# Later squares, paired value matmuls, mixing one tile behind and separate buffers for the last block in a transformer layer

## The edit

- The squares and sums of the later query rows stand later in the list, with wider gaps; the fill of that stretch goes at 3.0 columns a unit instead of 2.75.
- In a segment with no fill, two PVs and their sums go before the second pair of QKs and two after it, instead of four before.
- The "t" jobs write four buffers instead of two, and DVE mixes tile ch - 1 after it has prepared tile ch; a job "td" mixes the last.
- The last block's weights go to room of their own, in part in the keys' place once these are read, and its last four residual tiles to four more buffers. Stores have a semaphore for each row tile, and the last three weight loads are issued when the stores of the block before have landed.
- The last block's scaling of the attention output goes from GpSimd to DVE.
- The rotary tables and the first key and query weights are loaded when all 16 row tiles have come (tables before: after 12).

```diff
--- before.py
+++ after.py
@@ -114,10 +114,6 @@
                 8: [("n", "k", 2 * g + 1), ("sq", "q0", g)],
                 11: [("n", "q0", g)], 13: [("nd", g)]}
 
-    def row_guard(nt):
-        return {2: [("sq", "q", 2 * nt)], 4: [("n", "q", 2 * nt), ("sq", "q", 2 * nt + 1)],
-                6: [("n", "q", 2 * nt + 1)], 8: [("nd", NQD + nt - 1)]}
-
     start += quad(0) + weave(quad(1), guard(0))
     for g in range(2, NQD):
         extra = guard(g - 1)
@@ -127,24 +123,26 @@
     extra[4] = [("ch", NQD - 2)]
     extra[16] = [("ch", NQD - 1)]
     first += weave([("v", tt, 1) for tt in range(NTC)], extra)
+    items = {}
     for nt in range(1, NNT):
-        items = []
+        items[nt] = []
         for qd in range(NQD):
             it = ITEMS.index(("q", qd, nt))
-            items += [("e", it), ("o", it)]
-        extra = row_guard(nt - 1) if nt > 1 else {}
-        if nt > 2:
-            extra[7] = [("ch", NQD + nt - 3)]
-        first += weave(items, extra)
-    first += [("gap", 3.0), ("sq", "q", 6), ("gap", 1.0), ("n", "q", 6), ("sq", "q", 7),
-              ("gap", 1.0), ("n", "q", 7), ("ch", NQD + 1), ("nd", NQD + 2), ("ffn",)]
+            items[nt] += [("e", it), ("o", it)]
+    first += items[1]
+    first += weave(items[2], {5: [("sq", "q", 2)], 7: [("n", "q", 2), ("sq", "q", 3)]})
+    first += weave(items[3], {1: [("n", "q", 3)], 2: [("nd", NQD)], 5: [("sq", "q", 4)],
+                              7: [("n", "q", 4), ("sq", "q", 5)]})
+    first += [("gap", 2.0), ("n", "q", 5), ("ch", NQD), ("nd", NQD + 1),
+              ("gap", 6.0), ("sq", "q", 6), ("gap", 2.0), ("n", "q", 6), ("sq", "q", 7),
+              ("gap", 2.0), ("n", "q", 7), ("ch", NQD + 1), ("nd", NQD + 2), ("ffn",)]
 
     def ffn(j, gaps):
         jobs = [("wo", j, h, tt) for h in range(2) for tt in range(4)]
         jobs += [("gap", 3.0 * gaps), ("ln2", j), ("gap", 4.0 * gaps)]
         if j == 0:
             jobs.append(("ch", NQD + 2))
-        jobs += [("t", j, ch) for ch in range(NCH)]
+        jobs += [("t", j, ch) for ch in range(NCH)] + [("td", j)]
         jobs += [("gap", 2.0 * gaps)]
         jobs += [("k", j, dm) for dm in range(NCH)]
         jobs += [("gap", 2.0 * gaps)]
@@ -171,7 +169,7 @@
 
     if job[0] == "t":
         return 1.0
-    return 2.75 if job[0] in ("v", "e", "o", "n") else 3.0
+    return 3.0 if job[0] in ("v", "e", "o", "n") else 3.0
 
 
 def _advance(now, job):
@@ -286,10 +284,15 @@
     XR = A("XR", [128, 4096], BF16, offset=155648)
     Y = A("Y", [128, 4096], F32, offset=163840)
     YTB = [A(f"YTB{i}", [128, 520], F32, offset=180224 + 2080 * i) for i in range(2)]
+    YTB += [A(f"YTB{i}", [128, 520], F32, offset=188480 + 2080 * (i - 2)) for i in range(2, 4)]
     TMIX = [A(f"TMIX{i}", [128, 512], F32, offset=184384 + 2048 * i) for i in range(2)]
     GATE = [A(f"GATE{i}", [128, 512], F32, offset=188480 + 2048 * i) for i in range(2)]
     GV = [A(f"GV{i}", [128, 512], F32, offset=192576 + 2048 * i) for i in range(2)]
     XRES = [A(f"XRES{i}", [128, 512], F32, offset=196672 + 2048 * i) for i in range(4)]
+
+    WL = [A(f"WL{i}", [128, 4096], BF16, offset=65536 + 8192 * i) for i in range(4)]
+    XRES += [A(f"XRES{i}", [128, 512], F32, offset=147456 + 2048 * (i - 4))
+             for i in range(4, 8)]
 
     OST = A("OST", [128, 512], F32, offset=204864)
     RCP = A("RCP", [128, 256], F32, offset=206912)
@@ -334,7 +337,13 @@
             return WVB[:, 512 * cc:512 * cc + 512]
         return cs(QT, cc, 3)
 
+
+    LAST_LOADS = {26: (WL[0], 416), 27: (WL[1], 448), 28: (WL[2], 480), 29: (WF[2], 0),
+                  30: (WF[3], 0), 31: (WL[3], NU)}
+
     def weight_tile(i):
+        if i in LAST_LOADS:
+            return LAST_LOADS[i][0]
         return WO[i] if i < 2 else WF[i % 4]
 
     def ytile(tt, h=None):
@@ -362,8 +371,9 @@
         s_nout, s_nin = sem("normout"), sem("normin")
         s_wo = [sem(f"wo_in{h}") for h in range(2)]
         s_wf = [sem(f"wf_in{i}") for i in range(4)]
-        s_xr = [sem(f"xres{i}") for i in range(4)]
-        s_out = sem("outdma")
+        s_xr = [sem(f"xres{i}") for i in range(8)]
+        s_wl = {i: sem(f"wl_in{i}") for i in range(26, 32)}
+        s_out = [sem(f"outdma{tt}") for tt in range(4)]
 
         l_st, l_mv, l_ve, l_rs, l_nm = (
             sem("l_st"), sem("l_mv"), sem("l_ve"), sem("l_rs"), sem("l_nm"))
@@ -418,21 +428,22 @@
             for dst, src in ((GAMC, gam_h), (MURC, mur_h), (MUKC, muk_h)):
                 y.dma_start(out=dst[:], in_=src[:]).then_inc(s_const, 16)
             y.dma_start(out=IDF[:], in_=idf_h[:]).then_inc(s_idf, 16)
-            y.wait_ge(s_x[11], 16)
+            y.wait_ge(s_x[15], 16)
             for nt in range(NNT):
                 y.dma_start(out=TAB[nt][:], in_=tab_h[nt]).then_inc(s_tab[nt], 16)
 
             def load_residual(i):
                 j, h, tt = i // 8, i % 8 // 4, i % 4
                 row = 512 * j + 128 * tt
-                y.dma_start(out=XRES[i % 4][:],
+                b = i - 24 if i >= 28 else i % 4
+                y.dma_start(out=XRES[b][:],
                             in_=xres_h[row:row + 128, 512 * h:512 * h + 512]
-                            ).then_inc(s_xr[i % 4], 16)
+                            ).then_inc(s_xr[b], 16)
 
             def store(j, tt):
                 row = 512 * j + 128 * tt
                 y.wait_ge(d_ap, 8 * j + 4 + tt + 1)
-                y.dma_start(out=out_h[row:row + 128, :], in_=ytile(tt)).then_inc(s_out, 16)
+                y.dma_start(out=out_h[row:row + 128, :], in_=ytile(tt)).then_inc(s_out[tt], 16)
 
             def on(job):
                 kind = job[0]
@@ -469,9 +480,13 @@
                         load_residual(i)
                 elif kind == "wo":
                     i = INDEX[job]
-                    if i + 4 < 8 * NNT:
+                    if i + 4 < 28:
                         y.wait_ge(o_ev, i + 1)
                         load_residual(i + 4)
+                elif kind == "r" and job[1:] == (NNT - 2, 0, 0):
+                    y.wait_ge(k_mm, 8 * (NNT - 1))
+                    for i in range(28, 32):
+                        load_residual(i)
                 elif kind == "w" and job[2] == 1 and job[3] >= 2:
                     store(job[1], job[3] - 2)
                 elif kind == "ln3":
@@ -480,7 +495,8 @@
 
             for job in START + DURING + AFTER:
                 on(job)
-            y.wait_ge(s_out, 16 * NTC)
+            for tt in range(4):
+                y.wait_ge(s_out[tt], 16 * NNT)
 
 
         @block.gpsimd
@@ -496,6 +512,12 @@
             def load_wf(i):
                 src = (wo_h, wo_h, wkf_h, wkf_h, wr_h, wvf_h, wr_h, wvf_h)[i % 8]
                 half = (0, 1, 0, 1, 0, 0, 1, 1)[i % 8]
+                if i in LAST_LOADS:
+                    tile, units = LAST_LOADS[i]
+                    if units > 0:
+                        g.wait_ge(f_qk, units)
+                    g.dma_start(out=tile[:], in_=src[half]).then_inc(s_wl[i], 16)
+                    return
                 g.dma_start(out=weight_tile(i)[:], in_=src[half]).then_inc(
                     s_wo[i] if i < 2 else s_wf[i % 4], 16)
 
@@ -521,10 +543,12 @@
                     if nt == 0:
                         load_x(2)
                         load_x(3)
+                    elif nt == 1:
+                        g.wait_ge(s_x[15], 16)
                         load_wk(0)
+                    elif nt == 2:
+                        load_wk(1)
                         g.dma_start(out=WQ[0][:], in_=wq_h[0]).then_inc(s_wq[0], 16)
-                        load_wk(1)
-                    elif nt == 2:
                         g.wait_ge(x_mm, 16)
                         for x in range(2):
                             g.dma_start(out=WBB[x][:], in_=wb_h[x]).then_inc(s_wbb, 16)
@@ -572,7 +596,7 @@
                     if j == 0:
                         if 4 * h + tt in (1, 4, 6):
                             load_wf({1: 3, 4: 4, 6: 5}[4 * h + tt])
-                    elif tt == 3:
+                    elif tt == 3 and j < NNT - 1:
                         g.wait_ge(o_mm, INDEX[job] + 1)
                         load_wf(8 * j + 4 + h)
                 elif kind == "k":
@@ -581,12 +605,12 @@
                     g.wait_ge(k_rl, i + 1)
                     g.tensor_tensor(out=cs(QT, dm, j), in0=TMIX[i % 2][:],
                                     in1=TMIX[i % 2][:], op=ALU.mult).then_inc(k_sq, 1)
-                    if dm % 4 == 3:
+                    if dm % 4 == 3 and j < NNT - 1:
                         load_wf(8 * j + 6 + dm // 4)
                 elif kind == "t":
                     _, j, ch = job
                     i = INDEX[job]
-                    yt = YTB[i % 2]
+                    yt = YTB[i % 4]
                     g.wait_ge(t_ev, i + 1)
                     g.wait_ge(t_c0, i + 1)
                     if i >= 2:
@@ -601,8 +625,17 @@
                         deviation(16 + 8 * j + 4 + tt)
```

(89 more changed lines are left out.)

## The computation

```python
def attn(x):                                  # 16 heads of 64
    xn = (x - mean(x)) / sqrt(var(x) + 1e-5) * gamma
    q, k, v = heads(xn @ Wq), heads(xn @ Wk), heads(xn @ Wv)
    q = rotary(q) * 64 ** -0.5
    kt = einsum('bhnd,hde->bhne', rotary(k), W_bilinear)
    p = softmax(einsum('bhid,bhjd->bhij', q, kt))
    return merge(einsum('bhij,bhjd->bhid', p, v)) @ Wo

def ffn(x):
    x_prev = shift_down_one_row(x)            # zeros in row 0
    xr = mu_r * x + (1 - mu_r) * x_prev
    xk = mu_k * x + (1 - mu_k) * x_prev
    return sigmoid(xr @ W_r.T) * (square(relu(xk @ W_k.T)) @ W_v.T)

x = layernorm(x + attn(x))
x = layernorm(x + ffn(x))
```

## Baseline

| what | us |
|---|---|
| median of 2 runs | 1023.94 (1022.8 to 1025.07) |
| profiled execution, own time | 1025.83 |
| its span on the slowest core | 1024.3 |
| spans of the 8 cores | 1004.3 to 1024.3 |
| PE / ScalarE / DVE / POOL busy | 863.6 / 654.7 / 520.5 / 290.7 |

### One profiled run, no edit

The page is one execution under the profiler, slowest core; times in us unless marked ns, Lnnn a source line. Parts: engine busy times, 40 slices in busy tenths (PEclk is TensorE's granted clock), DMA queues, the critical chain, the costliest instruction groups (busy, mean ns, idle before and its releaser), DMA issues.

```text
span 1024.3 us, 20191 instructions; the slowest of 8 cores (1004.3 to 1024.3 us)
## 1 busy us (share of the span) xinstructions
PE 863.6 (84%) x6272; PEld 346.4 (34%) x6272; DVE 520.5 (51%) x1005; ACT 654.7 (64%) x695; POOL 290.7 (28%) x384
## 2 busy tenths in 40 slices
PE   3789998999978669869997986999798699983694
PEld 2463333333322223323332332333333333331341
DVE  3655664424466434564454446435545643564543
ACT  3542345788756667778887777788867778851112
POOL 6414554002323310434013023311302331042331
PEclk9989999999988879899998988999998999996697
DMA  8991200000313153502245440224435022436142
GB/s 209 297 197 21 45 20 13 2 3 12 72 27 70 31 106 69 120 1 42 43 83 133 86 112 1 42 43 84 124 87 121 1 34 51 84 100 151 37 83 83
DMA packets 24907, 75.33 MB, mean 74 GB/s; under 512 B 5352, under 2 KB 10856, under 8 KB 20072
## 3 DMA queue, kind: packets, MB, share of 16 engines
q0 software_dynamic: 9536, 48.50, 24.7%
q1 hardware_dynamic: 15272, 25.54, 8.1%
HBM read 101.55 MB, written 8.39 MB: 107 GB/s over the span
## 4 chain that ended last, share of the span: by engine, by line
PE 60%; issue 11%; DVE 9%; POOL 6%; DMA 5%; ACT 5%; SPq 3%; DVEq 0%; POOLq 0%; ACTq 0%
PE psO L1191 11%; PE psA L1168 6%; PE psL L1201 6%; PE psB L1168 5%; PE psG L1126 4%; PE psF L1138 4%; ACT PB L704 3%; SPq L452 3%; POOL TMIX L596 3%; PE psG L1015 2%; PE psG L1115 2%; DVE BNS L732 2%; PE psF L1015 2%; DMA QT<-EO 2%; PE psF L1047 2%
## 5 line engine op out<-in xcount | busy, mean ns | idle before, releaser
L704 ACT ACTIVATE PB<-psA,CVEC 128x1024 bf16<-128x1024 f32 x256 | 285.5, 1115 | 164.2 <-PE psA L1168 162.9
L704 ACT ACTIVATE PB<-psB,CVEC 128x1024 bf16<-128x1024 f32 x256 | 284.1, 1110 | 0.0
L1191 PE MATMUL psO<-PB,VT 128*64 128x512 bf16 x1024 | 147.9, 413 | 4.7 <-DVE OST L923 3.9
L1168 PE MATMUL psA<-QT,KTT 64*128 64x512 bf16 x512 | 103.5, 400 | 34.3 <-ACT PB L704 32.1
L1168 PE MATMUL psB<-QT,KTT 64*128 64x512 bf16 x512 | 102.9, 394 | 25.2 <-ACT PB L704 24.4
L547 POOL TENSOR_TENSOR EO<-TROT,TROT 128x512 bf16<-128x512 f32 x64 | 80.2, 1274 | 111.4 <-DVE TROT L802 96.8
L609 POOL TENSOR_TENSOR QT<-OST,RSP 128x512 bf16<-128x512 f32 x32 | 41.9, 1310 | 243.8 <-DVE RSP L934 239.5
L1201 PE MATMUL psL<-PB,ONES 128*32 128x256 bf16 x2048 | 85.6, 291 | 0.0
L934 DVE COPY RSP<-RCP 32x256 f32<-32x256 f32 x256 | 75.2, 294 | 7.9
L1191 PEld LDWEIGHTS psO<-PB,VT 128*64 128x64 bf16 x1024 | 50.8, 113 | 68.4 <-issue 45.8
L1168 PEld LDWEIGHTS psA<-QT,KTT 64*128 64x128 bf16 x512 | 25.6, 93 | 137.4 <-issue 137.4
(11 more groups left out here) (251 smaller groups left out, 1196.2 us busy)
## 6 DMA issues: line engine op xcount, KB each, us to landing
XTL<-xres POOLq DMA_DIRECT2D x16, 512.0 KB, 15.3
XRES<-xres SPq DMA_DIRECT2D x32, 256.0 KB, 4.4
WF<-wkf POOLq DMA_DIRECT2D x8, 1024.0 KB, 11.8
WF<-wr POOLq DMA_DIRECT2D x8, 1024.0 KB, 8.9
WF<-wvf POOLq DMA_DIRECT2D x8, 1024.0 KB, 8.5
out<-Y SPq DMA_DIRECT2D x16, 512.0 KB, 2.8
WF<-wo POOLq DMA_DIRECT2D x6, 1024.0 KB, 10.6
TAB<-tab SPq DMA_DIRECT2D x4, 1024.0 KB, 19.9
```

What stands on the lines that cost most here:

```text
L704: s.activation(out=PB[u % (2 * NPV)][:], in_=SBANK[u % 2][:], func=AF.Exp, scale=f32(0.125), bias=CVEC[:, blk:blk + 1]).then_inc(f_exp, 1)
L1168: ins = t.matmul(SBANK[u % 2][:, 512 * hh:512 * hh + 512], KTT[64 * hh:64 * hh + 64, 2048 * pr + 128 * kc:2048 * pr + 128 * kc + 128], QT[ ...
L1191: t.matmul(PSO[64 * hh:64 * hh + 64, :], VT[:, lo:lo + 64], PB[u % (2 * NPV)][:, 512 * hh:512 * hh + 512], start=(kc == 0), stop=(kc == NT ...
```

## Expected

PE was taken to set the pace in the attention loop, ScalarE close behind, and DVE to bound the second halves after it. 4 + 8 + 5 = 17 us off 1024 gave 1007 us, range 997 to 1018.

## Measured

New time over old: 0.9523, so faster.

The kernel went from 1023.53 us (median of 10 runs) to 977.01 us (median of 11), a ratio of 0.9523 (95% interval 0.949 to 0.9555): 46.5 us less, well under the forecast range of 997 to 1018 us. The profiled execution took 974.04 us.

A forecast was written before the change was run, and what follows sets the result against it.

The forecast's parts named there:

- paired PVs do little: Attention loop, segments without fill: PE's waits for ScalarE sum to only 32.1 us over thirty segments, and ScalarE works then.
- Mixing one tile behind: Transposed tiles' serial loop, 2.89 us a turn: POOL beside DVE makes it about 2.0 us; seven turns give 5 to 6 us.
- Stores, residual rows and the last scaling: After the attention: waits for store and late rows go, scaling moves from POOL to DVE; 8 us gained.
- The squares: Attention loop: a norm matmul waited 9.3 us for DVE's squares; gaps of 2 and 6 units take out about 8 us.
- emptier units: Attention at 3.0 columns: about 10 more units without filler, PE idling 0.3 to 0.5 us in each; 3 to 5 us lost.
- The start: Before the attention, a chain of statistics, normalising and transposing: reordered loads give about 0.
- The feared way to 1030 us: Late tables and key weights hold POOL at the first rotations, and emptier units cost more; slower by over 2%: chance 0.03.
- the forecast for the attention: Attention loop: about 8 us from the squares less 3 to 5 us for emptier units, net about 4 us.
- all behind it: After the attention: 8 us from stores, residual rows and scaling, plus 5 us from the mixing loop.

## Looking back

### Why the prediction was wrong

**The main cause: the order of PVs and QKs in segments without fill** (a segment is four units of the attention; one without fill has no other work of PE in it). I wrote that paired PVs do little, because PE's waits for ScalarE there summed to only 32.1 us, and that ScalarE works through those segments. That step failed: it put at nothing the largest term of the change, 19 to 22 us of the 46.5 us.

The row was misread. Its 30 waits are of the whole attention, and only 12 of them, 13.2 us, lie in the 12 segments that the new order changed; a second row, PE's waits ahead of the other PSUM tile, had 24.4 us more. Above all, PE's waits are no measure of what ScalarE loses. In these 12 segments ScalarE was idle for 18.8 us, up to 2.07 us at a time: it waited for a QK that stood behind four PVs and their sums. With two PVs before the third QK and two after it, it was idle for 2.8 us there. A segment took 4.67 us at full clock and up to 6.5 us at the lower one, and nine of the 12 take 4.0 to 4.1 us with the new order.

Put alone into the kernel before, this order took it from 1037.2 us to 1018.0 us on one chip; taken out of the changed kernel it lengthened the last 24 of the 32 attention blocks from 508.3 us to 530.1 us (20.3 us on the median of the eight cores).

**The clock was left out of the sum.** The old order makes PE idle in pieces (1.20 and 0.61 us in one segment) and then leaves a train that must be quick. Block 8 was granted 0.79, a mean of stretches at 1.2 and at 2.4 GHz, and PE's train of PVs took 1.60 us instead of 1.05 us: the slower train made ScalarE idle longer, and PE after it. With paired PVs the same block was granted 1.00 in the changed kernel, and 0.91 with the pairing alone. With products of zeros added in PE's idle time under the old order, 47 of 48 segments without fill took 4.67 us, where 28 of the same 48 had taken 5.5 to 6.4 us without the zeros. So of the 17.0 us that the 12 segments gained, an estimated 7.8 us are the order at full clock and about 9 us the clock. The page "TensorE: Matmul & The Clock Gate" of the Trainium skill describes, under "A second HAM failure mode: psum-queue depth-cycling", a PE that idles for short times between groups of matmuls and so falls back and forth between the two clocks. By that, the trace agrees: no wait of PE in the 12 segments was longer than 1.48 us, and the granted clock still fell.

**Mixing one tile behind was sized at a third of its worth.** I gave it 5 to 6 us after the attention and nothing in the attention. Inside the attention ScalarE copies the transposed tiles in its order between exponentials, and with two buffers each copy could wait for DVE's mix of two tiles before: 11.3 us in 12 waits, and three times PE then waited 2.84 us for ScalarE. With the mixing put back, the last 24 blocks took 7.5 us more. After the attention it was worth 8.0 us on the slowest core (106.2 us from the last exponential to the end, instead of 98.25 us). Of these the loop gave 4.4 us, near the forecast: its turn fell from 2.82 to 2.23 us, not to 2.0 us. The rest, which I had not counted, came behind the loop: from the start of the last pair of mixes to the end it took 54.2 us before, 54.7 us with the mixing put back and 51.8 us in the changed kernel, at a granted clock of 0.85, 0.84 and 0.90. Two cores of the changed kernel whose clock there was 0.86 took 53.5 us, so these 2.4 us go with the clock; how much of that the mixing brings about is not shown.

**Stores, residual rows and the last scaling** came out as forecast in the trace: 8.6 us gained between the last exponential and the last statistics, 8 us forecast. The first residual add came 11.3 us after the last exponential instead of 16.4 us, and the 3.36 us wait for the later rows is gone. No run takes these edits apart.

**The squares** were forecast at 8 us gained less 3 to 5 us for emptier units, the latter an estimate without a row behind it. With both put back the kernel took 977.3 us beside 975.4 us: 2 us. That the net comes near the forecast is in part luck, as neither term went as I wrote. Of the wait, 5.1 of the 9.3 us stayed. And the loss is not idle time in the emptier units but the denser fill of blocks 0 to 2: block 1 took 26.1 us instead of 21.8 us.

**The start** gave nothing, as forecast: the first exponential came at 168.8 us instead of 169.0 us. The feared way to 1030 us, late tables and key weights, did not happen. No run puts these loads back.

In sum, the forecast for the attention was 4 us and the traces of the slowest cores show 36 us; for all behind it 13 us, and they show 15 us. The parts add up to the whole: about 20 us for the order, 15.5 us for the mixing, 8.6 us for the stores, rows and scaling and 2 us for the squares are 46 us.

### What to carry to other kernels

Where two engines hand tiles to each other, read the idle time of both, and in the shortest repeating segment: here PE's waits for ScalarE, which I took for the whole loss, hid that ScalarE was idle for 18.8 us in 12 short segments, behind a long train of work placed ahead of its input. Put only as much work between two hand-offs as the other engine's own operation covers: here two PVs and their sums beside an exponential of 1.11 us, and not four. And price an idle piece of PE twice, as time and as what the granted clock of the same window makes of the matmuls behind it.

### What the hardware showed that I had not expected

DVE's mixes and GpSimd's subtraction slow each other when they run at once. In the changed kernel's loop after the attention (timelines of DVE and of POOL):

```profile
909.64 0.74 DVE L958 SCALAR_TENSOR_TENSOR XK<-TMIX,MUKC,YTB 128x512 bf16<-128x512 f32 x1
910.30 1.52 DVE L958 SCALAR_TENSOR_TENSOR XR<-TMIX,MURC,YTB 128x512 bf16<-128x512 f32 x1
...
921.37 0.74 DVE L958 SCALAR_TENSOR_TENSOR XR<-TMIX,MURC,YTB 128x512 bf16<-128x512 f32 x1
...
909.93 1.35 POOL L620 TENSOR_TENSOR TMIX<-YTB 128x512 f32<-128x512 f32 x1 [0.88 <-DVE YTB L912]
```

The same in a run with the mixing in turn, a tile mixed before the next is prepared, where the two never overlap:

```profile
940.85 1.03 POOL L620 TENSOR_TENSOR TMIX<-YTB 128x512 f32<-128x512 f32 x1 [1.79 <-DVE YTB L912]
...
942.65 0.74 DVE L955 SCALAR_TENSOR_TENSOR XR<-TMIX,MURC,YTB 128x512 bf16<-128x512 f32 x1
```

Beside a running subtraction the second mix took 1.52 us instead of 0.74 us and the subtraction 1.35 us instead of 1.03 us; the last mix, with POOL idle, took 0.74 us again. The first mix of a turn, which had begun before the subtraction and ran beside it only for its last 0.45 us, kept its 0.74 us. So the overlap gave 0.59 us a turn (2.82 to 2.23 us) where the durations alone allowed 1.03 us. The page "GPSIMD Engine Reference" of the Trainium skill, under "Key points", says that GpSimd shares its SBUF interfaces with VectorE and contends with DVE instructions that have two SBUF inputs; the mix is one, and the trace agrees.

The chips differed too, and on one of them the cores. In the profiled executions of four runs on one chip most cores were granted 0.81 from 100 to 170 us, steadily in each 10 us of it and so not as a mean of 1.2 and 2.4 GHz: all eight in one run, six of eight in the other three. The two others of these runs were granted 0.98 to 1.00, as all cores were in the executions on other chips. The cores at 0.81 had their first exponential at 178 to 182 us, the others of the same chip at 166 to 169 us. What makes a chip or a core grant 0.81 is not shown.
